# The rounded half of the expert weights, written by converting transfers that GpSimd issues

## The chip, the core and the metric

The kernel runs on one core of a Trainium2 chip. The core has five engines with instruction streams of their own: TensorE (PE in the profile, its weight loads PEld), VectorE (DVE), ScalarE (ACT), GpSimd (POOL) and SyncE (SP). They meet through semaphores. Data between the device memory and the on-chip memory is moved by 16 DMA engines, and a transfer is issued by an instruction of SP, ACT or POOL. The metric is the device time of one execution in microseconds (us).

## What is computed

Two decoder blocks run over `x` of 8 x 128 x 256 numbers. Each block has a mixer (a long convolution in the first, causal attention in the second) and a mixture of experts. Nearly all of the time goes to the experts. Cut to what matters:

```python
x = x + tanh(g_xattn[0]) * _L0_xattn_ref(ctx, ctx, layernorm(x), ...)
x = x + tanh(g_ffn[0])   * _L0_ffn_ref(layernorm(x), ...)     # 8 experts of 128, a shared one of 512
x = x + tanh(g_xattn[1]) * _L1_xattn_ref(layernorm(x), ctx, ctx)
x = x + tanh(g_ffn[1])   * _L1_ffn_ref(layernorm(x), ...)     # 32 experts of 176, a shared one of 352
# inside of both ffn references; combine is zero for experts that were not picked
g, u   = einsum('th,ehm->etm', xf, gate_w), einsum('th,ehm->etm', xf, up_w)
eo     = einsum('etm,emh->eth', silu(g) * u, down_w)
routed = einsum('te,eth->th', combine, eo)
shared = silu(xf @ sh_gate_w) * (xf @ sh_up_w) @ sh_down_w
```

## The kernel before

The hidden columns of all experts of a layer are cut into tiles of 128: 12 tiles in the first layer (`NT[0]`: 4 of the shared expert, 8 routed) and 47 in the second (`NT[1]`: 3 and 44). Every tile is computed for all 1024 tokens, in two halves `h` of 512. One tile has 768 weight columns (384 KB): 512 gate and up columns (the part called gu, 256 KB) and 256 down columns (128 KB).

A product of float32 numbers is made of three matmuls. Each operand is split into a rounded part (`_hi`, of the type fp32r that TensorE multiplies) and what is left over (`_lo`). The products are hi x hi, hi x lo and lo x hi. So a tile `t` needs `w_hi`, the rounded weights, and `w_lo = w_raw - w_hi`. Each of `w_raw`, `w_hi` and `w_lo` has two buffers, and tile `t` uses buffer `k = t % 2`.

How a tile goes through the engines in the routed loops:

- SP loads `w_raw` of tile t+2 (L248) when DVE has made the down part of `w_lo` of tile t. It also loads `cb`, the combine factors of a tile spread over 128 partitions (512 KB, L257; in the first layer L253), when DVE has used the old ones. The factors come out of `comb_rows`, a table in device memory that the kernel itself stores once per layer.
- ACT rounds the weights: `split_gu(t + 1)` (L393, 128x512, after gate and up of tile t-1 are done with the buffer) and the down part of tile t (L413, 128x256, after the down product of tile t-2). Then come `silu` (L397) and the rounding of the hidden values, `high` (L402).
- DVE makes `w_lo` (`split_gu` L729, `split_down` L734), then the two products of `hidden` (L714 with the combine factors, L716 with the up half), and last `hidden_low` (L721).
- PE runs `gate_up(t)` (L954, 24 matmuls), then `down(t - 1)` (L974, 12 matmuls). `gate_up(t)` waits for the gu part of `w_lo` of tile t, and for half 0 also for the hidden values of tile t-1, half 0, since these are read out of the banks that it overwrites.
- POOL is idle in the loops. It makes `w_lo` of tiles 0, 1, 2 and of the gu part of tile 3 of each layer (`first_low`, L339), from what ACT has rounded. Tiles 0 and 1 are rounded by `first_high` (L378, L379).

Every engine takes its instructions in the order in which they are written, so a wait holds up all that is queued behind it. Order and waits are written out by hand.

Of the kernel before, what the change touches and what calls it, by code (L numbers as in the profile page):

```python
# [54 lines left out]
GU = 2 * KT * P  # L55
# [3 lines left out]
def build(nc, a, out):  # L59
    with ExitStack() as ctx:  # L60
# [112 lines left out]
        w_in = [[sem(f"w_in{n}_{k}") for k in range(2)] for n in range(2)]  # L173
        c_in = [[sem(f"c_in{n}_{k}") for k in range(2)] for n in range(2)]
# [31 lines left out]
        def turn_before(t, h):  # L206

            return turn(t - 1, h) if isinstance(t, int) else 2 * t + (h - 1)

# [94 lines left out]
        def _(pool):  # L304
# [30 lines left out]
            def first_low(n, parts):  # L335
                for t, down in parts:
                    k, cols = t % 2, slice(GU, WCOLS) if down else slice(0, GU)
                    pool.wait_ge(L[n]["whi_d" if down else "whi_gu"], t + 1)
                    pool.tensor_tensor(w_lo[k][:, cols], w_raw[:, k, cols], w_hi[k][:, cols].bitcast(F32),  # L339
                                       ALU.subtract).then_inc(L[n]["first_lo"], 1)  # L340

# [8 lines left out]
            first_low(0, FIRST_LOW[4:])  # L350
            first_low(1, FIRST_LOW)
# [3 lines left out]
        def _(act):  # L355
# [30 lines left out]
            def experts(n, transposed):  # L386
                q, S0, N = L[n], SHARED[n], NT[n]

                def split_gu(t, k, landed=None):
                    act.wait_ge(w_in[n][k], 16 * (t // 2 + 1) if landed is None else landed)  # L390

                    act.wait_ge(q["gu_done"], turn(0, 1) if isinstance(t, int) and t == 2 else 2 * t - 2)
                    act.copy(w_hi[k][:, :GU], w_raw[:, k, :GU]).then_inc(q["whi_gu"], 1)  # L393

# [14 lines left out]
                def step(t, k, landed=None, last=False, split=True):  # L409
                    if not last and split:  # L410
                        split_gu(t + 1, 1 - k, landed)
                    act.wait_ge(q["down_done"], t - 1)
                    act.copy(w_hi[k][:, GU:], w_raw[:, k, GU:]).then_inc(q["whi_d"], 1)  # L413
# [27 lines left out]
                split_gu(2, 0)  # L441
# [9 lines left out]
                split_gu(3, 1)  # L451
                high(1, 1, 1)
                step(2, 0, split=False)
# [5 lines left out]
                with act.Fori(0, routed_pairs[n] - 1) as i:  # L459
                    for k in range(2):  # L460
                        step(2 * i + (S0 + k), (S0 + k) % 2, 16 * i + 16 * ((S0 + k + 1) // 2 + 1))
# [44 lines left out]
        def _(dve):  # L506
# [217 lines left out]
            def experts(n, transposed):  # L724
                q, S0, N = L[n], SHARED[n], NT[n]

                def split_gu(t, k):
                    dve.wait_ge(q["whi_gu"], t + 1)
# [3 lines left out]
                def split_down(t, k):  # L732
                    dve.wait_ge(q["whi_d"], t + 1)
# [3 lines left out]
                def step(t, k, r=None, last=False):  # L737
                    if not last:
                        split_gu(t + 1, 1 - k)
# [461 lines left out]
```

## Time and profile before

| | us |
|---|---|
| median of 3 runs | 704.9 |
| lowest and highest run | 703.95, 705.41 |
| span of the profiled execution | 701.0 |
| PE busy in the span | 659.5 |
| DVE, ACT, POOL busy | 452.2, 255.7, 61.5 |

The span is that of one profiled execution; its own time is not given apart from the runs. The median of the runs lies 3.9 us above the span, and that difference holds what lies outside of the first and last instruction. A time for the changed kernel is thus a span plus 3.9 us. The first 90 us or so are the convolution, 96 to 180 us the first expert layer, 185 to 280 us attention, and from 280 us on the second expert layer.

### The profile page before, as it was taken

The numbers are of one execution on the slowest core, as the hardware profiler recorded it, in microseconds if no ns is written. First come the engines' busy times: TensorE is split into PE (matmuls) and PEld (weight loads), VectorE is DVE, ScalarE is ACT, GpSimd is POOL, SyncE is SP. The second block draws the span as 40 slices with busy tenths as digits, with TensorE's granted clock in tenths as the row PEclk, the third lists the DMA queues.
The fourth block names the chain that finished last, engine by engine and source line by source line (L and its number), as shares of the span: only waits on it lengthen the run. The fifth ranks groups of instructions, "written<-read, shape, count | busy, mean of one in ns | idle before, by whom it ended". The sixth has DMA issues, their size and how long they took to land.

```text
span 701.0 us, 9279 instructions
## 1 busy us (share of the span) xinstructions
PE 659.5 (94%) x2926; PEld 504.2 (72%) x2926; DVE 452.2 (65%) x859; ACT 255.7 (36%) x469; POOL 61.5 (9%) x42
## 2 busy tenths in 40 slices
PE   5999599999979999984999999999999999999997
PEld 2544487888737778763788888888888888888885
DVE  7799854656597787682565665566665556556664
ACT  1200253433335556531333333433433333333332
POOL 3579220000000002010000000000000000000000
PEclk9999899999999999997999999999999999999999
DMA  7210302332100001005455444444444444444431
GB/s 223 86 45 1 80 29 103 107 112 97 46 0 1 0 1 46 2 22 134 138 122 118 112 110 108 109 105 105 107 115 109 111 113 113 109 111 107 105 83 60
DMA packets 23859, 59.68 MB, mean 85 GB/s; under 512 B 2713, under 2 KB 8889, under 8 KB 23713
## 3 DMA queue, kind: packets, MB, share of 16 engines
q1 hardware_dynamic: 21777, 56.44, 32.0%
q10 hardware_dynamic: 2064, 3.01, 1.3%
q8 instruction: 10, 0.16, 0.1%
q14 instruction: 8, 0.07, 0.0%
HBM read 56.90 MB, written 2.55 MB: 85 GB/s over the span
## 4 chain that ended last, share of the span: by engine, by line
PE 80%; DVE 12%; issue 3%; DMA 3%; ACT 2%; DVEq 1%; ACTq 0%
PE psum L954 46%; PE psum L974 21%; PE psum L1102 4%; PE psum L1092 3%; DVE arena L577 3%; PE psum L1115 2%; DVE nt L538 1%; DMA arena<-comb_rows 1%; PE psum L894 1%; PE psum L1091 1%; DMA comb_rows<-arena 1%; DVE bnst L556 1%; DVE arena L815 1%; DVE arena L811 1%; DMA X<-in_x_dram 1%
## 5 line engine op out<-in xcount | busy, mean ns | idle before, releaser
L954 PE MATMUL psum<-xT_hi,w_hi 128*128 128x512 f32 x472 | 188.2, 399 | 13.8 <-DVE arena L716 8.9
L954 PE MATMUL psum<-xT_hi,w_lo 128*128 128x512 f32 x472 | 188.5, 399 | 0.0
L954 PE MATMUL psum<-xT_lo,w_hi 128*128 128x512 f32 x472 | 187.3, 397 | 0.0
L714 DVE TENSOR_TENSOR arena<-arena 128x512 f32<-128x512 f32 x104 | 72.0, 692 | 168.1 <-ACT arena L397 156.5
L397 ACT ACTIVATE arena<-psum 128x512 f32<-128x512 f32 x118 | 70.4, 598 | 229.2 <-PE psum L954 229.2
L954 PEld LDWEIGHTS psum<-xT_hi,w_hi 128*128 128x128 f32 x472 | 89.3, 189 | 36.8 <-issue 12.3
L954 PEld LDWEIGHTS psum<-xT_lo,w_hi 128*128 128x128 f32 x472 | 89.0, 189 | 21.8 <-issue 0.2
L954 PEld LDWEIGHTS psum<-xT_hi,w_lo 128*128 128x128 f32 x472 | 89.1, 189 | 21.2
L402 ACT CAST h_hi<-arena 128x512 fp32r<-128x512 f32 x118 | 72.9, 617 | 75.7 <-DVE arena L716 63.1
L974 PE MATMUL psum<-h_hi,w_hi 128*128 128x512 f32 x236 | 93.1, 394 | 0.0
L974 PE MATMUL psum<-h_lo,w_hi 128*128 128x512 f32 x236 | 93.0, 394 | 0.0
L974 PE MATMUL psum<-h_hi,w_lo 128*128 128x512 f32 x236 | 91.8, 389 | 0.0
L721 DVE TENSOR_TENSOR h_lo<-arena,h_hi 128x512 fp32r<-128x512 f32 x118 | 81.6, 692 | 10.8 <-ACT h_hi L402 6.2
L716 DVE TENSOR_TENSOR arena<-arena,psum 128x512 f32<-128x512 f32 x104 | 71.4, 687 | 3.5
L974 PEld LDWEIGHTS psum<-h_hi,w_hi 128*128 128x128 f32 x236 | 44.3, 188 | 11.0
L974 PEld LDWEIGHTS psum<-h_hi,w_lo 128*128 128x128 f32 x236 | 44.3, 188 | 10.2
L974 PEld LDWEIGHTS psum<-h_lo,w_hi 128*128 128x128 f32 x236 | 44.3, 188 | 9.7
L729 DVE TENSOR_TENSOR w_lo<-w_raw,w_hi 128x512 fp32r<-128x512 f32 x51 | 35.0, 686 | 15.8 <-ACT w_hi L393 15.8
L393 ACT CAST w_hi<-w_raw 128x512 fp32r<-128x512 f32 x55 | 33.9, 616 | 10.4 <-DMA w_raw<-in_w_dram 10.4
L339 POOL TENSOR_TENSOR w_lo<-w_raw,w_hi 128x512 fp32r<-128x512 f32 (+1 forms) x14 | 15.1, 1100 | 218.6 <-ACT w_hi L378 160.2
L1102 PEld LDWEIGHTS psum<-V,arena 128*128 128x128 f32 x256 | 31.2, 192 | 2.9 <-issue 1.6
L1102 PE MATMUL psum<-V,arena 128*128 128x17 f32 (+1 forms) x256 | 31.4, 255 | 1.3 <-ACT arena L481 1.1
(119 smaller groups left out, 598.7 us busy)
## 6 DMA issues: line engine op xcount, KB each, us to landing
arena<-comb_rows SPq DMA_DIRECT2D x52, 512.0 KB, 3.7
w_raw<-in_w_dram SPq DMA_DIRECT2D x57, 384.0 KB, 4.9
arena<-lag_rows_dram SPq DMA_DIRECT2D x16, 128.0 KB, 2.9
comb_rows<-arena SPq DMA_DIRECT2D x1, 1320.0 KB, 14.1
V<-in_ctx_v_dram ACTq DMA_DIRECT2D x1, 1088.0 KB, 7.1
X<-in_x_dram ACTq DMA_DIRECT2D x2, 512.0 KB, 4.1
arena<-in_ctx_T_rev_dram SPq DMA_DIRECT2D x2, 512.0 KB, 6.5
KBD<-in_ctx_T_dram SPq DMA_DIRECT2D x16, 64.0 KB, 2.7
```

Of the source, the lines that this page charges most:

```text
L393: act.copy(w_hi[k][:, :GU], w_raw[:, k, :GU]).then_inc(q["whi_gu"], 1)
L397: act.activation(sg[:, h * HALF:(h + 1) * HALF], bank[2 * h], ACT.Silu).then_inc(q["silu_done"], 1)
L402: act.copy(h_hi[k][:, cols], hh[:, cols]).then_inc(q["hhi_done"], 1)
L577: dve.tensor_reduce(oA[:, :, bass.ds(h * A_HD, A_HD)], prod[k], AX.X, ALU.add).then_inc(conv_out, 1)
L714: dve.tensor_tensor(hh[:, cols], sg[:, cols], cb[slot][:, cols], ALU.mult).then_inc(q["sc_done"], 1)
L716: dve.tensor_tensor(hh[:, cols], hh[:, cols], bank[2 * h + 1], ALU.mult).then_inc(q["h_done"], 1)
L721: dve.tensor_tensor(h_lo[k][:, cols], hh[:, cols], h_hi[k][:, cols].bitcast(F32), ALU.subtract).then_inc(q["hlo_done"], 1)
L729: dve.tensor_tensor(w_lo[k][:, :GU], w_raw[:, k, :GU], w_hi[k][:, :GU].bitcast(F32), ALU.subtract).then_inc(q["wlo_gu"], 1)
L954: mm = pe.matmul(bank[2 * h + g], wp[:, w], xp[:, c, x], start=m == 0, stop=m == 3 * KT - 1)
L974: mm = pe.matmul(bank[4 + 2 * c + h], wp[:, w], hp[:, x], start=first and m == 0, stop=last and m == 2, skip_group_check=True)
L1092: pe.matmul(bank[j], qc[k][:, t, :], KBD[:, bass.ds(b, 1), t, h:h + HQ, :].rearrange("p o h s -> p (o h s)"), start=False, stop=True).then ...
L1102: mm = pe.matmul(out_bank(b)[:, c:c + C_HD + 1], PTs[j % 2][:, h, :], V[:, bass.ds(b, 1), head, :].rearrange("p o c -> p (o c)"), start=Tr ...
```

## The change

Tiles 0 and 1 of each layer stay as they are. From tile 2 on ACT no longer rounds weights. GpSimd issues two transfers for each tile, which read the same float32 weights in device memory once more and write them, converted to fp32r, into `w_hi`: `rounded_gu` (256 KB) and `rounded_down` (128 KB). DVE still subtracts, and now waits for both landings: `w_raw` (`w_in`) and `w_hi` (`gu_in`, `d_in`).

```diff
+            def rounded_gu(n, t, k):
+                q = L[n]
+                pool.wait_ge(q["gu_done"], turn(0, 1) if isinstance(t, int) and t == 2 else 2 * t - 2)
+                pool.dma_start(w_hi[k][:, :GU], wsrc[n](t)[:, 0:GU]).then_inc(gu_in[n][k], 16)
+
+            def rounded_down(n, t, k):
+                pool.wait_ge(L[n]["down_done"], t - 1)
+                pool.dma_start(w_hi[k][:, GU:], wsrc[n](t)[:, GU:]).then_inc(d_in[n][k], 16)
+
+            def rounded_rest(n):
+                N = NT[n]
+                pairs = (N - 4) // 2
+                with pool.Fori(0, pairs) as i:
+                    for k in range(2):
+                        rounded_down(n, 2 * i + (3 + k), 1 - k)
+                        rounded_gu(n, 2 * i + (4 + k), k)
...
+            for n in range(2):
+                if n == 1:
+                    first_low(1, FIRST_LOW[:4])
+                rounded_gu(n, 2, 0)
+                first_low(n, [(2, False)])
+                rounded_gu(n, 3, 1)
+                first_low(n, [(3, False)])
+                rounded_down(n, 2, 0)
+                first_low(n, [(2, True)])
+                rounded_rest(n)
...
-                def split_gu(t, k, landed=None):
-                    act.wait_ge(w_in[n][k], 16 * (t // 2 + 1) if landed is None else landed)
-
-                    act.wait_ge(q["gu_done"], turn(0, 1) if isinstance(t, int) and t == 2 else 2 * t - 2)
-                    act.copy(w_hi[k][:, :GU], w_raw[:, k, :GU]).then_inc(q["whi_gu"], 1)
...
-                    act.wait_ge(q["down_done"], t - 1)
-                    act.copy(w_hi[k][:, GU:], w_raw[:, k, GU:]).then_inc(q["whi_d"], 1)
...
-                def split_gu(t, k):
-                    dve.wait_ge(q["whi_gu"], t + 1)
+                def split_gu(t, k, pairs):
+                    dve.wait_ge(w_in[n][k], 16 * pairs)
+                    dve.wait_ge(gu_in[n][k], 16 * pairs - 16)
...
-                def split_down(t, k):
-                    dve.wait_ge(q["whi_d"], t + 1)
+                def split_down(t, k, pairs):
+                    dve.wait_ge(d_in[n][k], 16 * pairs - 16)
```

On ACT, in the loop over the routed tiles of the second layer, one tile of the two in a turn read before:

```order
L393 CAST w_hi1<-w_raw 128x512 [waits gu_done1]
L413 CAST w_hi0<-w_raw 128x256 [waits down_done1]
L396 REGISTER_ALU
L397 ACTIVATE arena<-psum 128x512 [waits gu_done1]
L396 REGISTER_ALU
L397 ACTIVATE arena<-psum 128x512 [waits gu_done1]
L402 CAST h_hi0<-arena 128x512 [waits h_done1] x2
```

and the same tile reads now:

```order
L428 ISA
L429 ACTIVATE arena<-psum 128x512 [waits gu_done1]
L428 REGISTER_ALU
L429 ACTIVATE arena<-psum 128x512 [waits gu_done1]
L434 CAST h_hi0<-arena 128x512 [waits h_done1] x2
```

The two roundings of weights are gone from ACT's stream, and nothing took their place.

On POOL, the second layer from tile 2 on (`in_w1_dram` is the second layer's weights in device memory) read before, down to the last instruction of the stream:

```order
L339 TENSOR_TENSOR w_lo0<-w_raw,w_hi0 128x512 [waits whi_gu1]
L339 TENSOR_TENSOR w_lo1<-w_raw,w_hi1 128x512 [waits whi_gu1]
L339 TENSOR_TENSOR w_lo0<-w_raw,w_hi0 128x256 [waits whi_d1]
L60 UNCONDITIONAL_BRANCH
```

and now, down to the end of the first tile in the new loop:

```order
L354 DMA w_hi0<-in_w1_dram 128x512 [waits gu_done1]
L348 TENSOR_TENSOR w_lo0<-w_raw,w_hi0 128x512 [waits gu_in1_0,w_in1_0]
L354 DMA w_hi1<-in_w1_dram 128x512 [waits gu_done1]
L348 TENSOR_TENSOR w_lo1<-w_raw,w_hi1 128x512 [waits gu_in1_1,w_in1_1]
L358 DMA w_hi0<-in_w1_dram 128x256 [waits down_done1]
L348 TENSOR_TENSOR w_lo0<-w_raw,w_hi0 128x256 [waits d_in1_0]
L363 UNCONDITIONAL_BRANCH
L363 ISA
L358 ISA [waits down_done1]
L358 DMA w_hi1<-in_w1_dram 128x256
L353 ISA
L354 ISA [waits gu_done1]
L354 DMA w_hi0<-in_w1_dram 128x512
```

A transfer stands ahead of each subtraction of the layer's start, and in the loop the gu transfer of a tile stands behind the down transfer of the tile before it.

On DVE, in the second layer's routed loop, the second tile of a turn read before:

```order
L729 TENSOR_TENSOR w_lo1<-w_raw,w_hi1 128x512 [waits whi_gu1]
L734 TENSOR_TENSOR w_lo0<-w_raw,w_hi0 128x256 [waits whi_d1]
L705 ISA
L707 REGISTER_ALU [waits silu_done1]
L714 TENSOR_TENSOR arena<-arena 128x512 [waits c_in1_1,hlo_done1]
L715 ISA
L716 TENSOR_TENSOR arena<-arena,psum 128x512 [waits sc_done1]
```

and now:

```order
L756 TENSOR_TENSOR w_lo1<-w_raw,w_hi1 128x512 [waits gu_in1_1,w_in1_1]
L761 TENSOR_TENSOR w_lo0<-w_raw,w_hi0 128x256 [waits d_in1_0]
L731 ISA
L733 REGISTER_ALU [waits silu_done1]
L740 TENSOR_TENSOR arena<-arena 128x512 [waits c_in1_1,hlo_done1]
L741 ISA
L742 TENSOR_TENSOR arena<-arena,psum 128x512 [waits sc_done1]
```

The order stays; what the first two wait for has moved from ACT's roundings to landings of transfers.

## Rows read from the trace of the kernel before

**Rows 1.** The page: busy time by engine, share of the span, instructions.
```profile
PE 659.5 (94%) x2926; PEld 504.2 (72%) x2926; DVE 452.2 (65%) x859; ACT 255.7 (36%) x469; POOL 61.5 (9%) x42
```

**Rows 2.** Busy time by stretch: stretch, length, engines, PE clock, DMA share, GB/s.
```profile
300.00:350.00 50.00, 39.21 (x163) 30.40 (x162) 27.88 (x67) 13.82 (x26) 1.91 (x2) 0.90 0.38 103
...
400.00:500.00 100.00, 100.00 (x432) 80.76 (x431) 59.41 (x96) 37.84 (x72) 0.00 (x0) 1.00 0.48 109
```

**Rows 3.** Chain that ended last, then waits: us in total, times, longest.
```profile
PE 80%; DVE 12%; issue 3%; DMA 3%; ACT 2%; DVEq 1%; ACTq 0%
```
```profile
PE psum L954 <- DVE arena L716: 8.9, 1, 8.9
...
PE psum L954 <- ACT arena L456: 1.4, 2, 0.7
```

**Rows 4.** ACT's roundings of weights: duration min/median/max in ns, first and last start.
```profile
L393 ACT CAST w_hi<-w_raw x55: 611/615/622, 96.7 to 674.9; 128x512 fp32r<-128x512 f32 x55
L413 ACT CAST w_hi<-w_raw x55: 399/401/410, 102.2 to 683.4; 128x256 fp32r<-128x256 f32 x55
```

**Rows 5.** One tile of the loop: gate_up in the chain; SP; DVE.
```profile
507.54 5.61 PE psum L954 x24
515.91 5.62 PE psum L954 x24
```
```profile
506.33 0.63 SPq L257 DMA_DIRECT2D arena<-comb_rows  x1
509.37 0.33 SPq L248 DMA_DIRECT2D w_raw<-in_w_dram  x1
```
```profile
508.16 0.69 DVE L729 TENSOR_TENSOR w_lo<-w_raw,w_hi 128x512 fp32r<-128x512 f32 x1
```

**Rows 6.** Timeline of the one tile whose weights landed late: PE, ACT, DVE.
```profile
339.71 0.40 PE L954 MATMUL psum<-xT_hi,w_hi 128*128 128x512 f32 x1
...
347.85 0.39 PE L974 MATMUL psum<-h_hi,w_lo 128*128 128x512 f32 x1
348.22 0.47 PE L954 MATMUL psum<-xT_hi,w_hi 128*128 128x512 f32 x1
```
```profile
345.01 0.62 ACT L393 CAST w_hi<-w_raw 128x512 fp32r<-128x512 f32 x1 [5.17 <-DMA w_raw<-in_w_dram]
```
```profile
345.67 0.69 DVE L729 TENSOR_TENSOR w_lo<-w_raw,w_hi 128x512 fp32r<-128x512 f32 x1 [5.09 <-ACT w_hi L393]
```

**Rows 7.** Landing times: ACT's early loads, 400 to 600 us, 336 to 347 us; SP.
```profile
w_raw<-in_w_dram ACTq DMA_DIRECT2D x2, 384.0 KB, 3.5
```
```profile
DMA to landing us min/median/max: 4.7/5.1/5.5
```
```profile
DMA to landing us min/median/max: 3.0/5.5/7.9
```
```profile
336.28 0.64 SPq L257 DMA_DIRECT2D arena<-comb_rows  x1
336.97 0.45 SPq L248 DMA_DIRECT2D w_raw<-in_w_dram  x1
338.50 0.62 SPq L257 DMA_DIRECT2D arena<-comb_rows  x1
```

**Rows 8.** Stretches of one tile in the columns of rows 2: no transfer, then two.
```profile
506.20:507.40 1.20, 1.20 (x7) 0.96 (x6) 1.20 (x2) 0.50 (x1) 0.00 (x0) 1.00 0.00 0
507.80:511.00 3.20, 3.20 (x15) 2.55 (x15) 1.39 (x3) 1.15 (x3) 0.00 (x0) 1.00 0.62 147
511.00:514.60 3.60, 3.60 (x17) 2.90 (x16) 2.12 (x4) 1.11 (x2) 0.00 (x0) 1.00 0.55 124
```

**Rows 9.** Start of the second expert layer: ACT, POOL, PE.
```profile
295.04 0.61 ACT L393 CAST w_hi<-w_raw 128x512 fp32r<-128x512 f32 x1
```
```profile
295.73 1.30 POOL L339 TENSOR_TENSOR w_lo<-w_raw,w_hi 128x512 fp32r<-128x512 f32 x1 [27.55 <-ACT w_hi L393]
```
```profile
300.33 0.40 PE L954 MATMUL psum<-xT_hi,w_hi 128*128 128x512 f32 x1
```

More of the change, by code:

```diff
@@ L173, in build @@
         w_in = [[sem(f"w_in{n}_{k}") for k in range(2)] for n in range(2)]
+        gu_in = [[sem(f"gu_in{n}_{k}") for k in range(2)] for n in range(2)]
+        d_in = [[sem(f"d_in{n}_{k}") for k in range(2)] for n in range(2)]
         c_in = [[sem(f"c_in{n}_{k}") for k in range(2)] for n in range(2)]
@@ L208, in turn_before @@
             return turn(t - 1, h) if isinstance(t, int) else 2 * t + (h - 1)
+        wsrc = [lambda t, n=n: a[f"w{n}"][bass.ds(t, 1)].rearrange("o p c -> p (o c)") for n in range(2)]
         block = ctx.enter_context(nc.Block())
@@ L337, in first_low @@
                     k, cols = t % 2, slice(GU, WCOLS) if down else slice(0, GU)
-                    pool.wait_ge(L[n]["whi_d" if down else "whi_gu"], t + 1)
+                    if t < 2:
+                        pool.wait_ge(L[n]["whi_d" if down else "whi_gu"], t + 1)
+                    else:
+                        if not down:
+                            pool.wait_ge(w_in[n][k], 32)
+                        pool.wait_ge(d_in[n][k] if down else gu_in[n][k], 16)
                     pool.tensor_tensor(w_lo[k][:, cols], w_raw[:, k, cols], w_hi[k][:, cols].bitcast(F32),
                                        ALU.subtract).then_inc(L[n]["first_lo"], 1)
+            def rounded_gu(n, t, k):
[12 more added lines that the diff above has]
+                        rounded_gu(n, 2 * i + (4 + k), k)
+                for t in range(4 + 2 * pairs, N):
+                    rounded_down(n, t - 1, (t - 1) % 2)
+                    rounded_gu(n, t, t % 2)
+                rounded_down(n, N - 1, (N - 1) % 2)
             diagonal(ident_bf, 3)
@@ L407, in out_of_banks, with step @@
                         act.copy(yT[:, t, h * HALF:(h + 1) * HALF], bank[4 + 2 * t + h]).then_inc(q["y_copied"], 1)
-                def step(t, k, landed=None, last=False, split=True):
-                    if not last and split:
-                        split_gu(t + 1, 1 - k, landed)
-                    act.wait_ge(q["down_done"], t - 1)
-                    act.copy(w_hi[k][:, GU:], w_raw[:, k, GU:]).then_inc(q["whi_d"], 1)
+                def step(t, k, last=False):
                     if last:
@@ L450, in experts @@
                 silu(1, 1)
-                split_gu(3, 1)
                 high(1, 1, 1)
-                step(2, 0, split=False)
+                step(2, 0)
                 for h in range(NHALF):
```

14 lines of the change are left out of this document (6 added, 8 removed).

## The prediction, made before the changed kernel ran

> **What bounds the kernel now.** I read the busy times first [rows 1], then the stretches [rows 2], then the chain and the waits [rows 3]. The reader is to see three things. PE is busy for 659.5 of 701.0 us and makes 80% of the chain. From 400 to 500 us PE is busy for 100.00 of 100.00 us at a granted clock of 1.00, which is the 2.4 GHz level, while ACT is busy for 37.84 and the DMA engines for a share of 0.48. And PE's only long wait in the expert layers is one of 8.9 us for DVE near 320 us. So in the loop over the tiles PE is the bound. A tile takes 515.91 - 507.54 = 8.37 us there [rows 5], which is 36 matmuls, and nothing that is taken from ACT can shorten it. What the change can do in the loop is to leave the 8.37 us alone or to lengthen them.
>
> **What is taken away.** ACT loses 55 roundings of 0.615 us and 55 of 0.401 us [rows 4], 55.9 us of its 255.7. In the loop ACT idles for over 60 us in 100 already [rows 2], so this is worth nothing there. At the start of the second layer one rounding of 0.61 us stands ahead of the router's sigmoid [rows 9], whose result DVE waits for and which leads to the 8.9 us stall. Its removal can give up to 0.6 us. ACT's other work also ends twice a wait of PE of 0.7 us [rows 3]. I count all this as at most 2 us of gain.
>
> **What is added in the loop, and the slack it has.** For each tile GpSimd issues two transfers of together 384 KB. Call T the moment at which PE ends down(t-3) and starts gate_up(t-1). In POOL's stream the gu transfer of tile t stands behind the down transfer of tile t-1, and that one waits for down(t-3). So neither goes out before T, though the buffer of gate and up was free 12 matmuls (2.8 us) earlier. Call x the time from T until the gu transfer has landed. DVE then subtracts (0.69), subtracts the down part, and makes hidden half 0, and only then may PE start gate_up(t). Queued behind DVE's new wait is thus all that PE needs next. What this chain costs I take from one tile of before that had the same lateness for another reason [rows 6]. There T was 339.71, the load of `w_raw` landed late, and DVE started its subtraction at 345.67, that is T + 5.96. PE started gate_up at 348.22, where its matmuls, one each 0.23 us, would have come to 347.85 + 0.23 = 348.08. So 5.96 us cost 0.14 us, the free limit is x = 5.82, and from DVE's start to gate_up it is 348.22 - 345.67 = 2.55 us. In the usual tile DVE starts at 508.16 [rows 5], 0.6 us after the chain's gate_up at 507.54, so 5 us of slack are there now. The change spends them.
>
> Beyond the limit the loss is not the whole excess. The transfers of tile t start at T, and gate_up(t) comes a whole tile of PE's work after T, so the loop that closes is two tiles long: 8.37 us of matmuls, then x, then 2.55 us. The time for a tile is P = max(8.37, (8.37 + 2.55 + x) / 2), so one us of excess costs half a us a tile. The gate_up that pay are those of tiles 5 to 11 in the first layer and 5 to 46 in the second: 7 + 42 = 49.
>
> **How large is x.** The trace has no transfer issued by GpSimd and none that converts, so I bound it by the loads of the same 384 KB issued by others [rows 7]. Lowest: 3.5 us, the early loads of ACT. Usual in the loop: 5.1 us (4.7 to 5.5). Highest: 7.9 us, the load at 336.97 that stood between two factor loads of 512 KB. With 0.1 us for the semaphore, x is 3.6, 5.2 or 8.0. Two reasons put it above 5.2. There are two issues one behind the other; SP's take 0.33 to 0.64 us each [rows 5, 7], and the second is the one that counts. And the new transfers meet others. Between 506.2 and 507.4 no engine moves data, but from 507.8 to 514.6 they do, at 147 and 124 GB/s [rows 8], and T is at 507.4 to 507.5. So they start just with the factor load that SP issued at 506.33 and run on beside the `w_raw` load of 509.37. The traffic of a tile goes from 896 to 1280 KB in 8.37 us. When DVE is late, its factor load moves closer still to the next T. I take 6.8, halfway between 5.6 (5.2 and one issue of 0.4) and 8.0, since the trace has both neighbours in this loop.
>
> The Trainium skill has a figure for such a transfer: page "DMA: Bandwidth & Descriptors", section "Anatomy of one DMA — SWDGE (gpsimd) path", puts it at about 2.0 us plus bytes over 436 GB/s, so an estimate of 2.6 us for 256 KB. No row here shows a transfer by GpSimd; the loads by SP that do show take 5.1 us for 384 KB where that figure would say 2.9. By it x would stay below 5.82 even behind the first transfer, and the sum would be the second case below.
>
> **The sum.** P = (10.92 + 6.8) / 2 = 8.86, which is 0.49 above 8.37, and 49 x 0.49 = 24 us. At the layers' starts POOL has to issue, await and then subtract. Before, ACT's rounding started at 295.04, POOL's subtraction at 295.73, and its 1.30 us ended 3.3 us ahead of gate_up(2) at 300.33 [rows 9]. Now the rounding of 0.61 gives way to 3.5 to 5.1 us, so it ends between 0.4 us ahead and 1.2 us behind: 0 to 1.2 us a layer, I take 0.5. The factor loads before the 8.9 us stall get one pair of new transfers beside them: 0 to 2 us, I take 1. Together about 26 - 0.6 = 25 to 26 us. Waits of PE of about a us are all over the loops' neighbourhood in this trace with the clock at 1.00; the one stretch of rows 2 below it, 0.90, holds the wait of 8.9 us. So I add nothing for the clock. Span 701 + 26 = 727, time 727 + 3.9 = 731 us.
>
> **Rivals.**
> - *Nothing happens in the loop.* If x stays under 5.82, the slack covers it all and only the starts are left: 704.9 + 0 to 3 us, 704 to 708. For it speaks that the usual 5.1 us plus an issue is still under the limit; against it, the missing gap in the traffic [rows 8].
> - *GpSimd's issue or the conversion is slow.* If each issue took 1.5 us or the converting halved the rate, x is 5.1 + 3 = 8.1 to 2 x 5.1 = 10.2 and P 9.5 to 10.6: 49 x 1.14 to 2.2 is 56 to 107 us, so 763 to 815. Nothing in the trace speaks for or against it.
> - *The load of `w_raw` becomes the late one.* SP issues it after the down subtraction, which now comes about 1.2 us after the gu landing instead of within 2 us of T as before [rows 5]. If it then takes 7.9 us as in rows 7, the loop through SP and DVE is 1.3 + 7.9 = 9.2 us, 49 x 0.83 = 41 us, 748 us. The Trainium skill says on the same page, section "Issuing engines are not separate DMA queues", that transfers interleave on the same 16 engines whoever issues them; by that rule a third transfer in the stretch lengthens the others. It lies inside of my range, on the same side.
> - *Faster.* The place is ACT's stream at the second layer's start. Without the rounding at 295.04 the sigmoid, the router on DVE, the store of the factors and the end of the 8.9 us stall all come 0.6 us earlier, and the two waits of 0.7 us go. That is 704.9 - 2 = 702.9. It decides only if x stays under 5.82 in every tile and the three first transfers of a layer are in time.
> - *It does not do what it says.* The order shows the roundings gone and the transfers there, so this has no chance worth a number.
>
> **Chances.** x between 5.9 and 8.5, one of the forecast or the `w_raw` case, 706.5 to 765: 54%. Slow issue or conversion, above 765: 18%. Nothing in the loop: 22%, of which 6% go to the side of slower by over 0.2% for the starts. Faster: 6%. About 0.2% (1.4 us) is what a measurement of this kernel can tell from no change. So faster 0.06, same 0.16, slower 0.78. The range leaves out the lowest and the highest tenth: 704 to 785.
>
> **What would show it.** The profile after should have about 34 us fewer in ACT's casts of 128x512 and 22 in those of 128x256. PE in the stretch from 400 to 500 us should be below 100, with waits that DVE's product with the up half ends, and DVE should wait for `w_hi` landings before its gu subtraction, about 4 to 6 us each. If PE stays at 100 of 100, x was under the limit. If DVE waits on `w_raw` instead, it is the third rival. If a tile takes over 9.5 us, issue or conversion is the cause. The DMA share should go from 0.48 to about 0.48 x 1280 / 896 = 0.69, less what a longer tile dilutes. I am wrong above all if x is misjudged: every us of it past 5.82 is 24.5 us of time.

## The result and the profile after

The changed kernel takes 763.75 us in the median of four executions (753.8 to 768.96), the kernel before 704.42 us beside it. The ratio is 1.0761, 95% interval [1.0698, 1.0825]; it leaves out the executions of 765.32 and 768.96 us, which count as the slower state, and by it the loss is 53.6 us. The profiled execution is the one of 753.8 us and has a span of 752.1 us, 51.1 more than before. The forecast was 731, a loss of 26. The sign was right and the time lies in the range, but the loss is over double of what was forecast. Time and span of one execution lie 1.7 us apart here, not 3.9: the 3.9 of the forecast set the median of the runs before against the span of another execution, and some 2 us of the 731 come from that.

The page, busy time by engine, answers to [rows 1]:

```profile
PE 668.8 (89%) x2918; PEld 505.5 (67%) x2926; DVE 449.8 (60%) x859; ACT 214.0 (28%) x359; POOL 119.3 (16%) x152
```

The stretches, in the columns of [rows 2]:

```profile
300.00:350.00 50.00, 39.41 (x162) 30.47 (x160) 24.86 (x73) 10.31 (x18) 5.95 (x10) 0.90 0.50 118
350.00:400.00 50.00, 40.43 (x160) 32.01 (x161) 24.69 (x40) 11.37 (x19) 5.28 (x10) 0.90 0.56 133
400.00:500.00 100.00, 91.66 (x382) 72.14 (x381) 52.02 (x85) 25.15 (x42) 10.55 (x20) 0.98 0.56 135
500.00:600.00 100.00, 90.60 (x386) 71.85 (x385) 51.65 (x84) 25.66 (x44) 11.61 (x22) 1.00 0.62 142
```

The chain that ended last, by engine, and the two waits that matter (in us: total, number of times, longest), against [rows 3]:

```profile
PE 51%; DMA 20%; DVE 18%; issue 7%; ACT 1%; DVEq 1%; POOLq 0%; POOL 0%; ACTq 0%
```

```profile
DVE w_lo L756 <- DMA w_hi<-in_w_dram: 201.1, 46, 12.2
...
PE psum L982 <- DVE arena L742: 48.8, 22, 8.6
```

PE was 100.00 of 100 us busy in the loop and is now 91.66, and the chain, 80% PE before, is 51% PE and 20% DMA. DVE waits 46 times for the new transfers, and PE's waits for DVE's second product (L742, before L716) have gone from one of 8.9 us to 22 with 48.8 us in sum. These 39.9 us of new waits and 668.8 - 659.5 = 9.3 us more of PE's busy time are nearly all of the 51.1.

How one slow tile of the loop is built shows in the chain around 500 us. It answers to [rows 5] and [rows 6]:

```profile
496.93 2.76 PE psum L1002 x12
499.69 0.02 issue
499.71 0.07 POOLq L358
...
500.37 0.09 POOL w_hi L358
500.46 0.03 issue
500.49 0.03 POOLq L354
500.52 0.49 issue
501.01 7.29 DMA w_hi<-in_w_dram
508.32 0.07 DVE w_lo L756
...
509.99 0.70 DVE arena L742
510.69 0.14 issue
510.82 5.84 PE psum L982 x24
```

PE ends a down product at 499.69 in this chain, GpSimd's second issue, the one of gate and up, starts 1.3 us later at 501.01, the landing takes 7.29 us more, and DVE's work another 2.50 us: 510.82. What PE has in hand lasts for 8.4 us only, so it waits. The next transfer of gate and up went out at 509.64 and DVE could start on it at 513.66 (DVE's timeline), 4.0 us later and in time.

```profile
508.32 0.69 DVE L756 TENSOR_TENSOR w_lo<-w_raw,w_hi 128x512 fp32r<-128x512 f32 x1 [6.04 <-DMA w_hi<-in_w_dram]
...
513.66 0.69 DVE L756 TENSOR_TENSOR w_lo<-w_raw,w_hi 128x512 fp32r<-128x512 f32 x1 [0.28 <-DMA w_hi<-in_w_dram]
...
526.69 0.69 DVE L756 TENSOR_TENSOR w_lo<-w_raw,w_hi 128x512 fp32r<-128x512 f32 x1 [6.57 <-DMA w_hi<-in_w_dram]
```

That is the pattern of the whole second layer: gate_up starts at 499.7, 510.8, 519.2, 529.2, 537.6, 548.8, 557.3 us, so a tile of 9.4 to 11.4 us and one of 8.4 in turn, with few exceptions. In the first layer the tiles take the same times as before, 8.37 us behind its start. The landings by layer show why. First 126 to 178 us, then 400 to 640 us, transfers, KB, median us to landing, against [rows 7]:

```profile
arena<-comb_rows SPq DMA_DIRECT2D x6, 512.0 KB, 3.8
w_raw<-in_w_dram SPq DMA_DIRECT2D x6, 384.0 KB, 3.0
w_hi<-in_w_dram POOLq DMA_DIRECT2D x6, 256.0 KB, 3.5
w_hi<-in_w_dram POOLq DMA_DIRECT2D x6, 128.0 KB, 3.3
```

```profile
w_raw<-in_w_dram SPq DMA_DIRECT2D x25, 384.0 KB, 3.1
w_hi<-in_w_dram POOLq DMA_DIRECT2D x25, 256.0 KB, 5.8
w_hi<-in_w_dram POOLq DMA_DIRECT2D x25, 128.0 KB, 3.6
```

The same transfer of 256 KB takes 3.5 us in the first layer and 5.8 in the second. What differs most among the transfers is SP's load of the factors. In the first layer it reads one row of the table and spreads it over 128 partitions. In the second it reads eight rows, each for 16 partitions. The trace's packets show that the second form uses only 8 of the 16 DMA engines. Each engine that takes part in a load ends it with a packet that raises the semaphore: in the kernel before, some 29 `w_raw` loads and 29 factor loads between 400 and 640 us leave 696 of these, which is 29 x 16 + 29 x 8. The factor load's packets of 4096 bytes take 282 ns in the mean there, and 177 ns in the first layer (in the changed kernel 270 and 203). This was the suspect for the experiments.

The start of the second layer, POOL's timeline, answers to [rows 9], and the place behind the long store of the factor table to [rows 6]:

```profile
295.04 0.57 POOL L354 DMA_DIRECT2D w_hi<-in_w_dram  x1 [25.25 <-PE psum L982]
298.17 1.29 POOL L348 TENSOR_TENSOR w_lo<-w_raw,w_hi 128x512 fp32r<-128x512 f32 x1 [2.57 <-DMA w_hi<-in_w_dram]
```

```profile
330.89 7.95 PE psum L982 x24
342.93 11.53 DMA w_hi<-in_w_dram
356.98 8.49 PE psum L982 x24
```

The first transfers are in time. Behind the store, where SP issues two factor loads and a `w_raw` load within 1.2 us (339.78 to 340.97), the gate and up transfer took 11.53 us instead of 3.5, and PE stood still for 7.0 us. Its clock fell with that. PE's timeline, the first, fourth and fifth matmul after the wait, and two further on:

```profile
356.98 0.77 PE L982 MATMUL psum<-xT_hi,w_hi 128*128 128x512 f32 x1 [7.01 <-DVE arena L742]
...
358.40 0.63 PE L982 MATMUL psum<-xT_hi,w_hi 128*128 128x512 f32 x1
358.82 0.63 PE L982 MATMUL psum<-xT_lo,w_hi 128*128 128x512 f32 x1
...
363.22 0.39 PE L982 MATMUL psum<-xT_hi,w_hi 128*128 128x512 f32 x1
363.45 0.40 PE L982 MATMUL psum<-xT_lo,w_hi 128*128 128x512 f32 x1
```

The matmuls come 0.43 us apart (granted clock 0.50 from 357.4 to 362.7 us, the 1.2 GHz level) for 5.7 us and then 0.23 apart. About 13 at 0.20 us extra are 2.6 us. It happened once more behind a new wait, at 471 us behind one of 2.75 us, for 8 matmuls or 1.6 us.

**Where the 51.1 us are**, by the starts of gate_up in both kernels: 1.7 us up to tile 5 of the second layer, of which 1.6 were there in the convolution already, which the change doesn't touch; 11.5 us in the three tiles behind the store (36.8 us against 25.3); 37.8 us in the 38 tiles from 378.2 to 734.2 us, 9.37 us each; 0.0 in the first layer.

### The profile page after: what moved, and what is told of

Read it like the earlier page. It is cut to its first block, busy times and chain, and to the rows that moved or that the text cites. A ratio compares the mean times of both kernels' runs of the same rounds, so it can differ in the third digit from the quotient of the medians.

```text
span 752.1 us, 9525 instructions
## 1 busy us (share of the span) xinstructions
PE 668.8 (89%) x2918; PEld 505.5 (67%) x2926; DVE 449.8 (60%) x859; ACT 214.0 (28%) x359; POOL 119.3 (16%) x152
## 3 DMA queue, kind: packets, MB, share of 16 engines
HBM read 78.52 MB, written 2.55 MB: 108 GB/s over the span
## 4 chain that ended last, share of the span: by engine, by line
PE 51%; DMA 20%; DVE 18%; issue 7%; ACT 1%; DVEq 1%; POOLq 0%; POOL 0%; ACTq 0%
PE psum L982 28%; DMA w_hi<-in_w_dram 18%; PE psum L1002 12%; PE psum L1120 3%; PE psum L1130 3%; DVE arena L603 2%; DVE arena L742 2%; DVE arena L740 2%; DVE nt L564 1%; PE psum L1143 1%; DVE arena L843 1%; DVE arena L839 1%; DVE w_lo L761 1%; DMA arena<-comb_rows 1%; PE psum L922 1%
## 5 line engine op out<-in xcount | busy, mean ns | idle before, releaser
L982 PE MATMUL psum<-xT_hi,w_hi 128*128 128x512 f32 x472 | 192.5, 408 | 53.8 <-DVE arena L742 48.8
L756 DVE TENSOR_TENSOR w_lo<-w_raw,w_hi 128x512 fp32r<-128x512 f32 x51 | 35.3, 692 | 202.1 <-DMA w_hi<-in_w_dram 201.1
L982 PEld LDWEIGHTS psum<-xT_hi,w_lo 128*128 128x128 f32 x472 | 90.3, 191 | 22.1
L358 POOL DMA_DIRECT2D w_hi<-in_w_dram x55 | 29.2, 531 | 437.5 <-PE psum L1002 437.5
L742 DVE TENSOR_TENSOR arena<-arena,psum 128x512 f32<-128x512 f32 x104 | 71.4, 687 | 3.6
L354 POOL DMA_DIRECT2D w_hi<-in_w_dram x55 | 29.3, 533 | 53.5 <-PE psum L982 46.4
L327 POOL TENSOR_TENSOR arena<-arena 128x1024 f32 (+2 forms) x17 | 30.4, 1791 | 24.2 <-PE psum L947 17.5
```

The source lines that it names most:

```text
L327: return pool.tensor_tensor(kv[k][:, t0 * B:t1 * B], src.unsqueeze(3).broadcast_to([P, n, A_HD, A_HD]), src.unsqueeze(2).broadcast_to([P, ...
L354: pool.dma_start(w_hi[k][:, :GU], wsrc[n](t)[:, 0:GU]).then_inc(gu_in[n][k], 16)
L358: pool.dma_start(w_hi[k][:, GU:], wsrc[n](t)[:, GU:]).then_inc(d_in[n][k], 16)
L742: dve.tensor_tensor(hh[:, cols], hh[:, cols], bank[2 * h + 1], ALU.mult).then_inc(q["h_done"], 1)
L756: dve.tensor_tensor(w_lo[k][:, :GU], w_raw[:, k, :GU], w_hi[k][:, :GU].bitcast(F32), ALU.subtract).then_inc(q["wlo_gu"], 1)
L982: mm = pe.matmul(bank[2 * h + g], wp[:, w], xp[:, c, x], start=m == 0, stop=m == 3 * KT - 1)
```

## The experiments

All ratios are against the kernel before on the same chip in the same job (703.1 to 703.6 us), with 95% intervals. "Loop" is the stretch from some 360 us on.

### One row instead of eight

```diff
-                        src = comb_dram[1][bass.ds(r * c, c), :].unsqueeze(1).broadcast_to([c, CHUNK, T])
+                        src = comb_dram[1][bass.ds(r * c, 1), :].broadcast_to([P, T])
```

`e2_one_row` makes this edit in the changed kernel, `b2_before_one_row` the same edit in the kernel before. Both write the same 512 KB, but leave out seven of a tile's eight rows of factors, so they serve to measure time and do not compute the reference.

> The second layer's factor load reads one row for all 128 partitions, as the first layer's does, instead of eight rows for 16 partitions each; the same 512 KB are written, so the factors used there are those of the first of the eight rows. Theory of the eight rows (a source with eight rows keeps the load on half of the engines, where the GpSimd transfer then waits): gu landings fall from 5.7 us to the 3.5 us of the first layer, the tile to 8.4 us and the time to 705 to 720 us. Rival (the sum of bytes, 1280 KB a tile): no change, 750 to 770 us. Second rival (GpSimd's issue or the conversion is slow): no change either.

> The kernel before, with the second layer's factor load reading one row for all partitions; the factors used are those of the first of the eight rows. The changed kernel with this load took 0.9953 of the kernel before. Theory (GpSimd's transfers cost next to nothing once that load is on 16 engines, and what was gained there is gained at the second layer's start by the faster load alone): 698 to 700.5 us, a loop of 8.37 us a tile, the start's long wait about 4 us shorter. Rival (the changed kernel gained from ACT's lighter stream): 702 to 704 us, no gain.

Measured 700.26 us, ratio 0.9953 [0.9934, 0.9971], and 700.06 us, 0.9956 [0.9941, 0.9971]. The changed kernel's loop is at 8.37 us a tile. Its landings and the stretch of 400 to 500 us:

```profile
arena<-comb_rows SPq DMA_DIRECT2D x29, 512.0 KB, 3.7
w_raw<-in_w_dram SPq DMA_DIRECT2D x29, 384.0 KB, 3.0
w_hi<-in_w_dram POOLq DMA_DIRECT2D x29, 256.0 KB, 3.4
w_hi<-in_w_dram POOLq DMA_DIRECT2D x29, 128.0 KB, 3.0
```

```profile
400.00:500.00 100.00, 100.00 (x432) 80.75 (x431) 58.37 (x96) 29.39 (x48) 12.72 (x24) 1.00 0.53 157
```

The bytes moved are the same, 157 GB/s now against 135, at a smaller DMA share (0.53 against 0.56). With the one-row load the whole change costs nothing that these intervals can tell, and it gains nothing either. Both kernels are some 3 us faster than the kernel before, and gain them behind the store: gate_up of tile 4 comes 16.0 to 16.5 us behind that of tile 3 instead of 20.2.

### Fewer bytes in the same form

```diff
-                        src = comb_dram[1][bass.ds(r * c, c), :].unsqueeze(1).broadcast_to([c, CHUNK, T])
-                        sp.dma_start(cb[k], src).then_inc(c_in[n][k], 16)
+                        src = comb_dram[1][bass.ds(r * c, c), 0:P].unsqueeze(1).broadcast_to([c, CHUNK, P])
+                        sp.dma_start(cb[k][:, 0:P], src).then_inc(c_in[n][k], 16)
```

> The changed kernel with the second layer's factor loads cut to 128 of 1024 columns, still from eight rows, so 64 KB instead of 512; the other columns are left as they are. Theory of the eight rows: the half of the engines that the load is on is free soon, the loop is at 8.37 us, 696 to 703 us. Rival (GpSimd's own issue and its two transfers in a row are late by themselves in this layer): the tile stays above 9 us, over 740 us.

Measured 699.38 us, 0.9928 [0.9903, 0.9952], loop at 8.37. The landing of 256 KB is 3.1 us. This kernel leaves out seven eighths of the factors, and with them 448 KB of traffic for each tile. Eight rows do no harm when they are short. With `e2_one_row`, where all bytes are still moved, this points to the time for which the load holds its 8 engines as what delays GpSimd's transfers.

### Sixteen rows, and the distance between rows

`e7_chunk8` cuts the table finer, so that a load reads 16 rows of 8 partitions and all 16 engines take part. `f0_pitch` and `f1_chunk8_pitch` put the rows 4608 bytes apart instead of 4096, for 8 and for 16 rows.

```diff
-CHUNK = 16
+CHUNK = 8
```

```diff
-                     nc.dram_tensor("comb_rows1", (ROUTED[1] * P // CHUNK, T), F32, kind="Internal").ap()]
+                     nc.dram_tensor("comb_rows1", (ROUTED[1] * P // CHUNK, T + 128), F32, kind="Internal").ap()[:, 0:T]]
```

> The factor table in device memory has a row for every 8 partitions, so the factor load reads 16 rows instead of 8 and the table's store, once in the second layer, writes 2640 KB instead of 1320. All outputs are as they should be. Theory of the eight rows: the loop falls to 8.4 us a tile as with one row; the longer store (14 to 16 us for 1320 KB) adds 5 to 15 us once, so 715 to 735 us. Rival (bytes): the tile stays at 9.4 us and the store adds to it, 760 to 785 us.

> The changed kernel, with the rows of the second layer's factor table 4608 bytes apart instead of 4096; it still reads eight rows a tile, so 8 engines carry the factor load. Measured so far: 763.75 us, packets of 4096 bytes take 282 ns in the mean against 173 for a single row. Theory 'row distance': rows a power of two apart get in each other's way in memory, and the slower packets are the larger part of the delay. Then the packets fall towards 173 ns, the 256 KB landing from 5.7 to about 4.5 us, and the time to 705 to 730 us. Rival 'eight engines': the delay is that of two rows' work queued on the same 8 engines, whatever the distance: packets stay at 250 to 290 ns, the time at 750 to 770 us.

> The table of 16 rows a tile (16 engines carry the factor load, 724.25 us measured with rows 4096 bytes apart), now with rows 4608 bytes apart. 'Row distance': packets fall from 248 ns towards 173, the 256 KB landing from 5.2 to 3.5 to 4 us, the loop goes to 8.4 us and the time to 700 to 710. 'Number of distinct rows': reading many rows at once is slower than one row at any distance, packets stay near 248 ns and the time at 718 to 730 us.

| source of the factor load | engines | mean packet, ns | 256 KB landing, us | time, us | ratio |
|---|---|---|---|---|---|
| 8 rows, 4096 apart (the changed kernel) | 8 | 270 | 5.8 | 763.75 | 1.0761 [1.0698, 1.0825] |
| 8 rows, 4608 apart | 8 | 247 | 5.3 | 749.18 | 1.0646 [1.0615, 1.0678] |
| 16 rows, 4096 apart | 16 | 248 | 5.2 | 724.25 | 1.0273 [1.0232, 1.0315] |
| 16 rows, 4608 apart | 16 | 242 | 4.0 | 722.24 | 1.0266 [1.0213, 1.0320] |
| 1 row | 16 | 200 | 3.4 | 700.26 | 0.9953 [0.9934, 0.9971] |

(Packets of 4096 bytes between 400 and 640 us; packets and landings are those of one execution each. The expectations give 282 ns for the changed kernel and 173 for one row: 282 is the mean of the kernel before, and no loop with a one-row load is below 192.) Going from 8 to 16 rows, and with that from 8 to 16 engines, is worth the most, 4.9 points. No run reads one row with 8 engines, so the share of the engines alone is not shown. The distance of the rows is worth 1.1 points at 8 engines and nothing at 16, so the theory that rows a power of two apart are what slows the packets is out: with the wider distance they stay at 242 to 247 ns. Reading many rows at once is slower than reading one, at either distance. The sixteen-row tables also make the long store twice as large (17.6 us to landing in `e7_chunk8`), but behind it lies less than half of what is left of their loss. In `f1_chunk8_pitch` the four tiles from 311 to 365 us take 54.2 us, where the kernel before takes 47.3 and the changed kernel, with the smaller store, 57.2. That is 6.9 us; the loop, in which most tiles take 8.4 us and one in five about 9.4, holds some 9 us more.

### The order of the two transfers

```diff
                     for k in range(2):
+                        rounded_gu(n, 2 * i + (4 + k), k)
                         rounded_down(n, 2 * i + (3 + k), 1 - k)
-                        rounded_gu(n, 2 * i + (4 + k), k)
```

`e1_gu_first` makes this edit, `e8_chunk8_gu_first` makes it together with `CHUNK = 8`.

> The only edit: in GpSimd's loop the gu transfer of tile t stands ahead of the down transfer of tile t-1. The gu transfer then goes out when gate_up(t-2) ends, 2.8 us before T, and without the 0.67 us of the transfer that stood ahead, so 3.5 us earlier. Theory (the time is lost because the gu landing, up to 8.1 us after T, passes the free limit of 5.8 us): landings fall to at most 4.6 us after T, the loops run at 8.37 to 8.5 us a tile, and the time is 705 to 720 us. Rival (the DMA engines are simply full, so that moving a transfer moves nothing): the tile stays near 9.4 us and the time at 750 to 770 us.

> The changed kernel with both edits: gu transfer ahead of the down transfer, and a factor table with 16 rows a tile. If each removes lateness of its own, the loop is at 8.37 us and only the longer store and the start remain: 707 to 716 us. If both remove the same lateness, it stays at the 719 to 724 us of each alone.

Measured 722.23 us, 1.0258 [1.0221, 1.0295], just above the 705 to 720 that was expected. The gate and up transfer now goes out some 3.4 us earlier, since its buffer is free 2.8 us sooner and no issue stands ahead of it, and it lands in 3.1 us. The lateness has moved to the down transfer, for which DVE waits ahead of the same products:

```profile
w_hi<-in_w_dram POOLq DMA_DIRECT2D x27, 256.0 KB, 3.1
w_hi<-in_w_dram POOLq DMA_DIRECT2D x28, 128.0 KB, 5.3
```

```profile
DVE w_lo L761 <- DMA w_hi<-in_w_dram: 133.2, 43, 4.9
```

With the 16-row table as well it is 709.02 us, 1.0080 [1.0063, 1.0097]: the loop is at 8.37, and what is left lies in two tiles behind the store (11.0 and 9.9 us). Of the 7.6 points each remedy alone takes away about 5, and both together 6.8: with either the late tiles become fewer and shorter, and only with both does the loop have slack in every tile.

### The down part alone

`e5_down_only` lets ACT round gate and up as before; GpSimd writes the 128 KB of the down part only.

```diff
                         rounded_down(n, 2 * i + (3 + k), 1 - k)
-                        rounded_gu(n, 2 * i + (4 + k), k)
...
+                def split_gu(t, k, landed=None):
+                    act.wait_ge(w_in[n][k], 16 * (t // 2 + 1) if landed is None else landed)
...
+                    act.copy(w_hi[k][:, :GU], w_raw[:, k, :GU]).then_inc(q["whi_gu"], 1)
```

> One part of the change alone: GpSimd writes only the down part of the rounded weights (128 KB a tile), and ACT rounds the gu part as before. Theory (free limit 5.8 us after T, landings of 3.5 us that go out at T): 702 to 706 us, the loop at 8.37 us. Rival (any GpSimd transfer in DVE's way costs in this layer): a tile over 8.6 us, over 712 us.

Measured 723.95 us, 1.0269 [1.0234, 1.0304], a clear miss. A lone transfer of 128 KB takes 5.4 us in the loop:

```profile
w_hi<-in_w_dram POOLq DMA_DIRECT2D x27, 128.0 KB, 5.4
```

```profile
DVE w_lo L767 <- DMA w_hi<-in_w_dram: 135.0, 36, 5.1
```

I had reasoned from the 3.6 us that the down transfer takes in the changed kernel. Here it goes out 0.65 to 1.9 us behind the factor load (SP 441.65 and POOL 442.30, SP 432.07 and POOL 433.94), and DVE starts at 448.92 and 439.12 on what it brings. That is nearly the 5.8 us of 256 KB in the changed kernel: here the size of GpSimd's transfer matters less than what is ahead of it.

### Without use of the data, without conversion

`d1_plain_waited` is the kernel before, with ACT's roundings, and the same two transfers per tile without conversion into a spare tile, for which DVE waits as in the changed kernel. `d3_conv_waited` is the same with a spare tile of type fp32r. `d2_plain_unwaited` copies the 384 KB in one transfer, and no engine but GpSimd waits for it.

```diff
+        w_sc = [take(WCOLS).bitcast(F32) for k in range(2)]
...
+                pool.dma_start(w_sc[k][:, :GU], wsrc[n](t)[:, 0:GU]).then_inc(gu_in[n][k], 16)
...
+                    dve.wait_ge(gu_in[n][k], 16 * pairs - 16)
...
+                    dve.wait_ge(d_in[n][k], 16 * pairs - 16)
```

> The kernel before, with ACT's roundings as they were, and GpSimd's transfers added as plain float32 copies into a spare tile, whose landings the subtractions also wait for as in the changed kernel. Theory (what costs is the landing of the extra transfers and the wait for it, conversion or not): 745 to 770 us, the gu landings in the second layer at 5 to 7 us. Rival (the conversion is what is slow): landings under 4.5 us and 704 to 715 us.

> As the kernel with plain transfers into the spare tile that DVE waits for (ratio 1.070 to the kernel before), but the transfers convert to fp32r. Theory (conversion costs a few tenths of a us a transfer): ratio 1.065 to 1.09, like the changed kernel's 1.076. Rival (conversion is a large part of the landing): a ratio over 1.10.

> The kernel before with one plain float32 transfer of 384 KB a tile added on GpSimd, at the same moments, into a spare tile whose landing nothing but GpSimd's next transfer waits for. Theory (the extra bytes hurt by the wait for them alone): 703 to 707 us, the loop at 8.37 us. Rival (the extra bytes slow the loads of raw weights and factors so far that PE waits for these): over 715 us.

Measured 753.41 us, 1.0703 [1.0647, 1.0759]; 762.96 us, 1.0840 [1.0799, 1.0881]; 706.69 us, 1.0049 [1.0032, 1.0067]. So nearly the whole loss is there without any conversion, and nearly none of it when DVE doesn't wait, with the same bytes moved (in one transfer a tile instead of two). It is the wait for the landing, not the traffic taken from others. The copy that nobody waits for took 6.7 us to land, and `w_raw` beside it 6.4, and the loop stayed at 8.37. Converting adds 1.4 points between the first two. The landings don't say how: in the first layer 256 and 128 KB take 3.3 and 2.7 us plain and 3.2 and 2.5 converted, in the second 5.5 and 4.3 against 5.7 and 3.5. That stays open.

### A table with one row for each expert

A tile of 128 columns touches at most two experts of 176. `g1_before_expert_rows` stores each expert's row once (128 KB instead of 1408) and loads the factors of a tile with two transfers, each from one row. It computes what the kernel before computes. `g2_after_expert_rows` is the same edit in the changed kernel, and `h1_expert_rows_pitch` puts the rows of that table 4608 bytes apart.

```diff
-                        c = P // CHUNK
-                        src = comb_dram[1][bass.ds(r * c, c), :].unsqueeze(1).broadcast_to([c, CHUNK, T])
-                        sp.dma_start(cb[k], src).then_inc(c_in[n][k], 16)
+                        e = r * P // HID[1]
+                        m = (e + 1) * HID[1] - r * P
+                        for p0, p1, row in ((0, m, e), (m, P, e + 1)) if m < P else ((0, P // 2, e), (P // 2, P, e)):
+                            sp.dma_start(cb[k][p0:p1, :], comb_dram[1][row].unsqueeze(0).broadcast_to([p1 - p0, T])).then_inc(c_in[n][k], 16)
```

> A version meant to be kept, made from the kernel before. A tile of 128 hidden columns touches at most two experts of 176, so the factor table of the second layer keeps one row an expert (128 KB stored once instead of 88 and 1320 KB), and each factor load becomes two loads of one row each, for the partitions below and above the expert boundary; SP's loop over the second layer is written out. All outputs are as they should be. Theory: the loads run on 16 engines, the long wait at the second layer's start shrinks as with one row (4 us) and the tile after it, late because of the long store (1.8 us), too: 697 to 700.5 us. Rival (twice as many factor loads to issue, or their latency, eat it): 702 to 705 us.

> The changed kernel with the same factor table and loads. All outputs are as they should be. Theory (only the landings matter, and with loads on 16 engines they come in time): the loop at 8.37 us a tile and 697 to 702 us, within 0.3% of the version made from the kernel before. Rival (the two factor loads make the GpSimd transfers late again): a tile over 8.5 us, over 708 us.

> The changed kernel with a table of one row an expert and two factor loads of one row a tile (710.86 us measured with rows 4096 bytes apart; packets 241 ns in the mean), now with rows 4608 bytes apart. 'Row distance': packets 173 ns, no late tiles, 698 to 702 us. 'Distinct rows or the second issue': two loads under way at once slow each other at any distance, packets stay at 220 to 245 ns, and the time at 706 to 716 us.

`g1_before_expert_rows` takes 698.24 us, 0.9922 [0.9907, 0.9937], and is faster than both kernels of this study. The loop is unchanged at 8.37 us. The gain lies at the store, whose landing takes 2.0 us instead of 14.1:

```profile
315.76 0.33 SPq L263 DMA_DIRECT2D comb_rows<-arena  x1
317.74 2.25 SPq L258 DMA_DIRECT2D arena<-comb_rows  x4
```

```profile
comb_rows<-arena SPq DMA_DIRECT2D x1, 128.0 KB, 2.0
```

Gate_up of tile 4 comes 13.8 us behind that of tile 3, and 20.2 in the kernel before.

`g2_after_expert_rows` takes 710.86 us, 1.0124 [1.0095, 1.0153], where I had expected 697 to 702: a miss. In the profiled execution, which at 704.98 us took less than the median, most tiles take 8.37 us, but some, as those that end at 401.4 and 410.7, take 8.5 to 10.1. At 401.8 SP's two issues, 1.08 us long, fall together with GpSimd's: SP 401.83, POOL 401.87 and 402.54, and DVE gets its weights at 408.24, 5.7 us after the second. The packets of 4096 bytes take 241 ns, though all 16 engines are in use. The wider distance gives 709.26 us, 1.0074 [1.0038, 1.0110], packets of 251 ns and a 256 KB landing of 5.3 us, with an interval that overlaps the other's. So the distance is not what keeps the landings late. Two one-row loads under way at once are no substitute for one here, and whether their different rows or their number is the cause, no run tells apart.

## Why the prediction was wrong in size

**What bounds the kernel: right.** PE bound the loop, and freeing ACT gave nothing. The two groups of roundings are gone, 33.9 + 22.1 us; ACT's busy time fell by only 41.7, since they had partly run beside other instructions of ACT. With slack in the loop, as in `e2_one_row` against `b2_before_one_row`, the two differ by 0.2 us of 700, which is less than the intervals can tell.

**The mechanism: right.** DVE waits for `w_hi` landings, 201.1 us in 46 waits, 4.4 us each where 4 to 6 were forecast. PE waits for DVE behind that. `w_raw` was never the late one.

**The formula: right, if x is that of the late tile.** P = (8.37 + 2.55 + x) / 2 holds over a pair of tiles. PE's end is from here on the start of the product's last matmul plus its 0.23 us, 499.52 for the one above. DVE started at 508.32, so x was 8.80, and 519.25 - 499.52 = 19.7 us up to the second gate_up is 8.37 + 2.55 + 8.80. And the free limit of 5.82 held: in the first layer x is 4.5 to 5.1, worked out from the timelines, and no tile is late.

**The step that failed is "How large is x", the one value for all tiles.** Over the 38 tiles from 376 to 725 us, from the timelines of PE, POOL and DVE, in us (the later half are the 19 tiles with the largest x):

| | forecast | mean of all | the later half | the earlier half |
|---|---|---|---|---|
| PE's end to the second issue | 0.5 | 1.46 | 1.46 | 1.46 |
| issue to DVE's start | 6.3 | 5.40 | 6.33 | 4.48 |
| x | 6.8 | 6.87 | 7.79 | 5.94 |
| P by the formula | 8.86 | 8.90 | 9.36 | |

Measured was P = 9.37. The mean of x was forecast almost exactly, and that was luck and of no use. GpSimd's next transfer is released by the down product ahead of PE's wait, so it has that wait, some 2 us, as a head start; what it has in hand beyond its need is thrown away, and the late tile of each pair sets the time. That is 38 x (9.37 - 8.86) = 19 us. The mean itself was right by two errors that cancel: the way from PE's end through the semaphore and the first issue is 1.46 us, not 0.5, and the landing is 5.4, not 6.3.

Which of two tiles is late goes with SP's factor load. In 16 of the 19 of the later half it goes out ahead of the gate and up transfer, in 16 of the 19 of the earlier half behind it; the means are 1.5 us ahead and 0.5 us behind. The four landings of over 7.2 us (PE's end at 459.8, 499.5, 537.6 and 612.5) all have it 0.6 to 1.4 us ahead. In the kernel before it went out 1.1 us ahead of PE's end [rows 5], and the prediction did name this neighbour. But it saw it as traffic, and took `w_raw`'s 5.1 us as the price of being beside it [rows 7]. That load went out 3.0 us behind the factor load. With the one-row factor load at the same place ahead of it it lands in 3.1 us, as the timeline of SP in `b2_before_one_row` and its landings between 400 and 640 us show:

```profile
511.96 0.33 SPq L257 DMA_DIRECT2D arena<-comb_rows  x1
514.99 0.33 SPq L248 DMA_DIRECT2D w_raw<-in_w_dram  x1
```

```profile
w_raw<-in_w_dram SPq DMA_DIRECT2D x28, 384.0 KB, 3.1
```

It takes 3.1 us also in the changed kernel, where it goes out 1.9 us ahead of the eight-row load. So the 5.1 come from the eight rows and not from being second in SP's queue, and the sum to form was 3.0 + 5.1 = 8.1 us from the issue of the factor load. The changed kernel shows the same number: in all 19 of the 38 tiles in which the factor load goes out ahead of the gate and up transfer, DVE starts 7.95 to 8.64 us after the issue of the factor load, whether GpSimd's issue was 0.6 or 2.5 us behind it. With the factor load 1.1 us ahead of T, as before, that alone gives x = 7.0, and more where the late DVE makes the factor load itself go out later.

**Two further terms.** The three tiles behind the store cost 11.5 us and not 3 x 0.49: the trace showed two factor loads and a `w_raw` load in 2.2 us there and a landing of 7.9 [rows 7], but I used it as the upper end for the loop and not for its own place, where the landing came out at 11.5 as well. I also left the clock out ("I add nothing"); it took 2.6 us of these, and 1.6 us of the loop's. Against that the 7 tiles of the first layer were charged 0.49 each and cost nothing, 3.4 us too much: I used loads of the second layer for both. Together 26 + 19 + 10 - 3.4 is about 52, against 51.1. Two small errors hide each other in this too: the 2 us forecast for the starts of the layers and the pair of transfers there did not come (0.1 us up to tile 5), and 1.6 us of the measured lie in the convolution.

**The rivals.** Nothing in the loop: true of the first layer, and of the second with a one-row factor load. Slow issue or conversion: an issue takes 0.53 us and plain copies lose nearly the same (converting is worth 1.4 points at most), so not this, though the time fell at its lower end (763). The sign that I gave for it, a tile of over 9.5 us, was therefore no good one; late tiles pass it for another reason. `w_raw` late: no. Faster by ACT's stream at the second layer's start: gate_up of tiles 2 and 3 stand 1.6 us later than before, as all since the convolution, and that of tile 4 1.3 us, so at most 0.3 us shows of it.

**The DMA share** was forecast as 0.69 less what a longer tile dilutes, 0.69 x 8.37 / 9.37 = 0.62; measured 0.56 to 0.62.

**What the landings say of the two rules.** The 256 KB took 3.5 us in the first layer and 3.1 in `e3_short_factors`, beside light traffic, and 5.8 beside the eight-row load. By the estimate of 2.6 us that the prediction works out from the Trainium skill (page "DMA: Bandwidth & Descriptors", section "Anatomy of one DMA — SWDGE (gpsimd) path") no tile would have been late, and in those two cases none is; the trace stands 0.5 to 0.9 us above it there. The rule that would have warned stands in the Trainium skill, page "DMA: Bandwidth & Descriptors", section "Rules for kernel authors", under "Use all 16 engines": a transfer whose outermost dimension has fewer than 16 entries is confined to that many engines. The packets of the kernel before agree (696 = 29 x 16 + 29 x 8), and e7_chunk8 shows what it is worth once somebody waits for another transfer.

## What to carry to other kernels

Before a transfer is put on the path that feeds the bound engine, look at which DMA engines its neighbours hold and until when, counted from the neighbour's issue: a load from fewer than 16 rows had cost this kernel nothing in its loop, and some 3 us in all, for as long as its neighbours had slack, and cost over 50 us when they had none. Where a loop's lateness changes from turn to turn, size it by the late turn and not by the mean, since what an early turn gains is thrown away. And count the way to a transfer from the end of the releasing instruction to the start of the issue that counts, with every issue ahead of it.

## What the runs showed of the hardware

- A load of 512 KB from 8 rows used 8 DMA engines, from 16 rows or from one row 16.
- 4096-byte packets took 192 to 200 ns in the mean when 128 of them read one row, 242 to 248 from 16 rows and 247 to 282 from 8 (306 in `d2_plain_unwaited`, beside a copy of 384 KB); rows 4608 instead of 4096 bytes apart took 23 ns off with 8 rows and 6 with 16. Two one-row loads at once had 224 (without GpSimd's transfers) to 251.
- A GpSimd issue took 0.53 us, the next started 0.67 us after it, and the first started 0.8 us after PE's end of the product that released it.
- What was issued 0.6 to 3 us behind one eight-row load of 512 KB was in use 7 to 8.7 us after that load's issue: `w_raw` 8.1 us in the kernel before, GpSimd's 256 KB 7.95 to 8.64 in the changed kernel, its 128 KB 7.05 and 7.27 in `e5_down_only`.
- A GpSimd transfer of 128 KB took 5.4 us and one of 384 KB 6.7 us beside the eight-row load, while SP's `w_raw` of 384 KB, once it was issued 1.9 us ahead of that load instead of 3.0 us behind it, took 3.1.
- After a wait of 7.0 us PE's granted clock stood at the 1.2 GHz level for 5.7 us; after one of 2.75 us for 3.4 us, beginning 0.8 us after PE had started again. After waits of 2.69 and 2.81 us at 549 and 624 us it stayed at 1.00.
